# Ones-matmuls of a key tile in two halves of 256 columns, for the tile two steps back

### Which function is being tuned?

```python
q, k = _fq_sym(q * scale, axis=-1), _fq_sym(k, axis=-1)   # 8 bits per row
v = _fq_sym(v, axis=2)
attn = softmax(einsum('bhqd,bhkd->bhqk', q, k))           # 16 heads, 4096 queries, 8192 keys, head width 16
attn = _fq_unsigned(attn, axis=-1)                        # 8 bits, scaled by the row's maximum
out = einsum('bhqk,bhkd->bhqd', attn, v)
...
x = x + out @ Wp + bp                                     # then a recurrent block and a mixture of experts
```

### Which lines change?

`sums` does half of the columns of each of its four matmuls per call: 256 in place of 512, so a key tile takes two calls and eight matmuls. In the usual octets both calls are for step j-2: the first stands between the two `products`, the second behind them, and `pv` of the same tile, which stood between, now follows the second. Before, all 512 columns stood behind the second `products`, for step j-1. In a unit's first octet the order is changed to match, and at the end the last two tiles are closed.

```diff
@@ -565,12 +565,14 @@
                 if part == 1:
                     mm.then_inc(s_ready, 1)
 
-            def sums(oct_no, j):
-
-                pe.wait_ge(exp_done, 2 * (oct_no * OCT + j) + 2 + HALVES)
+            def sums(oct_no, j, half):
+                if half == 0:
+                    pe.wait_ge(exp_done, 2 * (oct_no * OCT + j) + 2 + HALVES)
                 for n in range(SUB):
-                    mm = pe.matmul(ps_o[32 * n:32 * n + VT, :], ones_z[:, :], y[:, j, n * 512:(n + 1) * 512], start=False, stop=False)
-                mm.then_inc(z_done, 1)
+                    mm = pe.matmul(ps_o[32 * n:32 * n + VT, half * 256:(half + 1) * 256], ones_z[:, :],
+                                   y[:, j, n * 512 + half * 256:n * 512 + (half + 1) * 256], start=False, stop=False)
+                if half == 1:
+                    mm.then_inc(z_done, 1)
 
             def pv(oct_no, j, opens, closes):
                 g = j // GRP
@@ -603,38 +605,43 @@
             def between(u, n, j, first, starts):
 
                 if not first:
+                    sums(n if j >= 2 else n - 1, (j - 2) % OCT, 0)
+                elif j < 2:
+                    if not starts:
+                        sums(n - 1, OCT - 2 + j, 0)
+                elif j == 3:
+                    if not starts:
+
+                        pe.wait_ge(pv_copied, u)
+                    pv(n, 0, True, False)
+                    sums(n, 0, 0)
+                    sums(n, 0, 1)
+                elif j == 4:
+                    sums(n, 1, 1)
+                elif j == 5:
+                    sums(n, 2, 1)
+                    sums(n, 3, 0)
+                elif j > 5:
+                    sums(n, j - 2, 0)
+
+            def behind(u, n, j, first, starts):
+
+                if not first:
+                    sums(n if j >= 2 else n - 1, (j - 2) % OCT, 1)
                     pv(n if j >= 2 else n - 1, (j - 2) % OCT, False, False)
                 elif j < 2:
                     if not starts:
+                        sums(n - 1, OCT - 2 + j, 1)
                         pv(n - 1, OCT - 2 + j, False, j == 1)
                 elif j == 3:
-                    if not starts:
-
-                        pe.wait_ge(pv_copied, u)
-                    pv(n, 0, True, False)
+                    pv(n, 1, False, False)
+                    sums(n, 1, 0)
                 elif j == 4:
                     pv(n, 2, False, False)
-                    sums(n, 1)
+                    sums(n, 2, 0)
                 elif j > 4:
+                    sums(n, j - 2, 1)
                     pv(n, j - 2, False, False)
-
-            def behind(u, n, j, first, starts):
-
-                if not first:
-                    sums(n if j else n - 1, (j - 1) % OCT)
-                elif j == 0:
-                    if not starts:
-                        sums(n - 1, OCT - 1)
-                elif j == 3:
-                    pv(n, 1, False, False)
-                    sums(n, 0)
-                elif j == 4:
-                    sums(n, 2)
-                elif j == 5:
-                    sums(n, 3)
-                    sums(n, 4)
-                elif j > 5:
-                    sums(n, j - 1)
 
             def octet(hs, hm, c, o, first):
                 u = unit(hs, c)
@@ -679,9 +686,10 @@
                     pe.wait_ge(n_copied, 1)
             over(pe, octet)
             end = UNITS * NOCT - 1
-            sums(end, OCT - 1)
-            pv(end, OCT - 2, False, False)
-            pv(end, OCT - 1, False, True)
+            for j in (OCT - 2, OCT - 1):
+                sums(end, j, 0)
+                sums(end, j, 1)
+                pv(end, j, False, j == OCT - 1)
 
         @block.scalar
         def _(act):
```

More of the change, by code:

```diff
@@ L605, in between @@
                 if not first:
-                    pv(n if j >= 2 else n - 1, (j - 2) % OCT, False, False)
+                    sums(n if j >= 2 else n - 1, (j - 2) % OCT, 0)
                 elif j < 2:
                     if not starts:
-                        pv(n - 1, OCT - 2 + j, False, j == 1)
+                        sums(n - 1, OCT - 2 + j, 0)
                 elif j == 3:
@@ L614, in between @@
                     pv(n, 0, True, False)
+                    sums(n, 0, 0)
[10 more added lines that the diff above has]
+                    sums(n if j >= 2 else n - 1, (j - 2) % OCT, 1)
+                    pv(n if j >= 2 else n - 1, (j - 2) % OCT, False, False)
+                elif j < 2:
+                    if not starts:
+                        sums(n - 1, OCT - 2 + j, 1)
+                        pv(n - 1, OCT - 2 + j, False, j == 1)
+                elif j == 3:
+                    pv(n, 1, False, False)
+                    sums(n, 1, 0)
                 elif j == 4:
                     pv(n, 2, False, False)
-                    sums(n, 1)
+                    sums(n, 2, 0)
                 elif j > 4:
+                    sums(n, j - 2, 1)
                     pv(n, j - 2, False, False)
-            def behind(u, n, j, first, starts):
-                if not first:
-                    sums(n if j else n - 1, (j - 1) % OCT)
-                elif j == 0:
-                    if not starts:
-                        sums(n - 1, OCT - 1)
-                elif j == 3:
-                    pv(n, 1, False, False)
-                    sums(n, 0)
-                elif j == 4:
-                    sums(n, 2)
-                elif j == 5:
-                    sums(n, 3)
-                    sums(n, 4)
-                elif j > 5:
-                    sums(n, j - 1)
             def octet(hs, hm, c, o, first):
```

### What does the profiler show before the change?

How to read it: one execution, slowest core, us unless ns; L and a number is a source line. 1 busy time by engine, 2 the same in 40 slices (tenths; PEclk the granted TensorE clock), 3 DMA queues, 4 the chain that set the end, 5 groups by cost and what they waited for, 6 DMA issues and landing times. The chain is left out here.

```text
span 8253.6 us, 172634 instructions
## 1 busy us (share of the span) xinstructions
PE 7155.2 (87%) x46660; PEld 1982.4 (24%) x46660; DVE 6006.5 (73%) x9927; ACT 5061.4 (61%) x5034; POOL 4011.6 (49%) x2497
## 2 busy tenths in 40 slices
PE   6773799999999999999999999999999986666666
PEld 4331112222222222222222222222222213323333
DVE  4336899998898989989898898989999203333333
ACT  3441027777777777777777777777777862332222
POOL 0110017676676767667676676767677760000000
PEclk6675569999999999999999999999999996777677
DMA  1221000000101010100000100010000010000000
GB/s 55 71 76 34 13 8 11 14 10 14 16 10 14 10 14 10 16 14 10 14 10 14 16 10 14 10 14 12 14 10 9 9 39 18 16 10 10 10 10 5
DMA packets 570252, 142.98 MB, mean 17 GB/s; under 512 B 437910, under 2 KB 559385, under 8 KB 569242
## 3 DMA queue, kind: packets, MB, share of 16 engines
q1 hardware_dynamic: 570138, 141.87, 9.0%
HBM read 85.35 MB, written 44.04 MB: 16 GB/s over the span
## 5 line engine op out<-in xcount | busy, mean ns | idle before, releaser
L769 DVE TENSOR_REDUCE mx<-ps_a 128x512 f32 (+1 forms) x8192 | 5079.1, 684 | 478.5 <-PE ps_a L555 311.7
L713 ACT ACTIVATE y<-ps_s,scale 128x1024 f32<-128x1024 f32 x4096 | 4349.6, 1110 | 1216.2 <-PE ps_s L563 1208.8
L758 POOL TENSOR_SCALAR p_int<-y 128x2048 f16<-128x2048 f32 x2048 | 3886.3, 1898 | 1797.5 <-ACT y L713 1790.2
L555 PE MATMUL ps_a<-k_max,q_op 48*128 (+1 forms) x8192 | 2883.2, 400 | 130.8 <-DMA q_op<-q_parts_dram 111.2
L563 PE MATMUL ps_s<-q_op,k_sum 54*128 54x512 bf16 x8192 | 2745.8, 388 | 165.6 <-DVE mx L769 52.3
L572 PE MATMUL ps_o<-y,ones_z 128*32 128x512 f32 x16384 | 2200.9, 611 | 0.5 <-ACT y L713 0.5
L563 PEld LDWEIGHTS ps_s<-q_op,k_sum 54*128 54x128 bf16 x8192 | 618.9, 93 | 2961.3 <-ACT y L713 1702.0
L581 PE MATMUL ps_o<-p_int,v_tile 128*32 128x512 f16 x8192 | 829.4, 395 | 15.0 <-POOL p_int L758 14.7
L555 PEld LDWEIGHTS ps_a<-k_max,q_op 48*128 48x128 bf16 x8192 | 641.5, 94 | 401.2 <-issue 371.6
L572 PEld LDWEIGHTS ps_o<-y,ones_z 128*32 128x32 f32 x16384 | 333.6, 108 | 515.3 <-issue 484.4
L581 PEld LDWEIGHTS ps_o<-p_int,v_tile 128*32 128x32 f16 x8192 | 210.2, 93 | 840.7 <-issue 763.4
(11 more groups left out here) (241 smaller groups left out, 3195.3 us busy)
## 6 DMA issues: line engine op xcount, KB each, us to landing
k_sum<-k_sum_dram SPq DMA_DIRECT2D x512, 54.0 KB
k_parts_dram<-k_parts_t SPq DMA_DIRECT2D x96, 128.0 KB
k_sum_dram<-k_parts_t SPq DMA_DIRECT2D x192, 64.0 KB
k_max<-k_parts_dram SPq DMA_DIRECT2D x48, 256.0 KB, 6.1
q_op<-q_parts_dram SPq DMA_DIRECT2D x192, 64.0 KB, 2.2
v_tile<-v_int SPq DMA_DIRECT2D x512, 20.0 KB, 2.1
q_parts_dram<-q_parts_t SPq DMA_DIRECT2D x64, 128.0 KB, 1.9
k_x<-ctx SPq DMA_DIRECT2D x32, 256.0 KB, 2.8
```

What stands on the lines that cost most here:

```text
L555: pe.matmul(ps_a[b % BANKS][:, :], q_op[0:MAX_ROWS, c, qb * P:(qb + 1) * P], k_max[:, h % 2, bass.ds(o * (OCT * P) + kh * 512, 512)], star ...
L713: act.activation(y[:, j, half * (QC // 2):(half + 1) * (QC // 2)], ps_s[:, half, :], ACT.Exp, scale=scale[:, j // GRP, j % GRP:j % GRP + 1 ...
L758: pool.tensor_scalar(p_int[:, j % 4, :], y[:, j, :], 255.0, HALF, ALU.mult, ALU.add).then_inc(rounded, 1)
L769: vec.tensor_reduce(mx[:, qb, bass.ds(o * 2 + kh, 1)], ps_a[(qb * 2 + kh) % BANKS][:, :], AX.X, ALU.max).then_inc(a_reduced, 1)
```

### How fast was the old version?

| | us |
|---|---|
| median of three runs | 8273.41 |
| profiled execution, its own time | 8255.33 |
| its span | 8253.6 |
| TensorE busy | 7155.2 (87%) |
| VectorE busy | 6006.5 (73%) |
| ScalarE busy | 5061.4 (61%) |
| GpSimd busy | 4011.6 (49%) |
| VectorE `mx<-ps_a` L769, busy | 5079.1 |
| its idle time before, of it ended by `ps_a` L555 | 478.5, 311.7 |
| TensorE `ps_o<-y,ones_z` L572, busy (16384 instructions for 8192 matmuls) | 2200.9 |

### Did it help?

The kernel now needs 1.3% less time.

The changed kernel takes 8172.91 us, the median of four runs (8152.93 to 8175.73), against 8273.34 us before (four runs as well): a ratio of 0.9873, 95% interval 0.9856 to 0.9891, 100 us faster. The profiled execution took 8152.93 us, its span is 8151.2 us.

What follows compares the result with a forecast made beforehand. The prediction took VectorE to set the pace in 30 of attention's 32 units, with gains only in its waits on TensorE: 63 + 39 + 10 us, so 8273 - 112 = about 8160 us, range 8080 to 8290.

Steps and rivals of the forecast that it cites:

- in the even stretch nothing is to be won: Middle of an octet: VectorE sets the pace at 0.65 us a reduction, TensorE has about 0.2 us room; no gain.
- The edge of an octet: VectorE's waits at octet edges: a block shorter by about 0.2 us covers most of 0.44 us; estimated 63 us.
- The sizes of the blocks: TensorE's blocks between maxima: 0.33 and 1.00 us become about 0.55 and 0.78 us, with the same columns.
- doubling the instructions costs TensorE little: In TensorE's ones-matmuls: eight weight loads of a set pass in 0.16 us, so twice the count should cost little.
- the forecast's way to a slower kernel: Two 256-column sets take 1.3 us, not 1.0; TensorE becomes the limit, about 8460 us; chance of slower 0.15.
- First octets: First octet of each unit: backlog of ones-matmuls falls from five tiles to four; 1.3 us x 30 = 39 us.
- The last head: Last head, without maxima: the evener blocks may give some 10 us.

### Why the total came out as forecast, and two steps of the sum did not

**Main cause.** The kernel got 100 us faster (8273.34 to 8172.91) because the longest stretch in which TensorE gives VectorE no new score block shrank from 1.00 to 0.78 us. Attention runs in steps of one key tile, eight steps to an octet and eight octets to a unit; in each step VectorE reduces four score blocks, out of three banks. With a 1.00 us block of ones-matmuls it ran dry once per step, for 0.2 us, and a little later TensorE waited 0.2 us for a bank that VectorE still held. A step in the even stretch, the middle of an octet, fell from 2.605 to 2.430 us. TensorE's own work did not shrink. Its maxima matmuls start 0.23, 0.64, 0.42 and 1.32 us apart in such a step before, of which 0.19 us is the wait, and 0.23, 0.88, 0.23 and 1.10 us after: 2.42 us without the wait and 2.44. The waits of its weight loads for VectorE between 1300 and 6500 us (us in total, times, longest), before and after:

```profile
PEld ps_s L563 <- DVE mx L769: 489.0, 1451, 2.8
```

```profile
PEld ps_s L563 <- DVE mx L777: 87.5, 302, 0.8
```

No part of the change does it alone: with the ones-matmuls halved but left in one place the step stayed at 2.610 us, with full width two tiles back at 2.606, and with full width and the two blocks swapped at 2.606. The set spread in whole matmuls, two in each place, was not tried, so whether the half width as such is needed stays open.

Two steps in eight, steps 1 and 5, gained nothing (2.62 us before, 2.65 now). A second set of value matmuls keeps their block at 1.00 us. It also adds about 0.2 us to TensorE's work in them, so they alone would not show that the length of the block is what counts.

**The step that failed: "in the even stretch nothing is to be won".** The prediction divided 18.14 us by 28 reductions, took 0.65 us for VectorE's own pace, and so forecast no gain there. The pace is 0.60 us; the rest was a wait, too small for the timeline to show as one. This stretch brought the largest part of the gain: octets 2 to 6 of a unit went from 21.07 to 20.46 us, 0.61 x 5 x 30 = 92 us. Four of the eight steps of such an octet won 0.175 us each, the other four nothing. That TensorE waited 0.2 us for a bank in the same tile was read as proof that VectorE was the limit. (The gaps that the prediction sets against each other, 0.33 and 0.23 us, give 0.10; the 0.2 comes out of the starts of the matmuls, 0.42 against 0.23 us.) Both engines waited for each other once per tile, at different moments.

**The edge of an octet, forecast at 63 us, brought nothing.** VectorE still waits 0.28 us there (0.27 before), and the last step of an octet and the first of the next took 5.42 us together before and 5.44 now. Measured against eight even steps, an octet had 21.07 - 8 x 2.605 = 0.23 us on top before and has 20.46 - 8 x 2.430 = 1.02 us now; about 0.43 us of that is the two steps whose block stayed at 1.00 us, the rest the two at the edge. The forecast had the block ahead of the edge shrink by 0.2 us. But the maxima on either side of an edge start 1.48 us apart before and 1.43 after (medians of octets 2 to 6), where those around the long block inside the octet went from 1.32 to 1.10. TensorE's first pairs behind the loop's jump come slowly, as its weight loads in the changed kernel show, first at an edge, then in the tile after it.

```profile
3041.32 0.16 PEld L572 LDWEIGHTS ps_o<-y,ones_z 128*32 128x32 f32 x8 [0.26 <-issue]
...
3042.26 0.09 PEld L563 LDWEIGHTS ps_s<-q_op,k_sum 54*128 54x128 bf16 x1 [0.57 <-issue]
3042.49 0.09 PEld L555 LDWEIGHTS ps_a<-k_max,q_op 48*128 48x128 bf16 x1
3042.76 0.09 PEld L563 LDWEIGHTS ps_s<-q_op,k_sum 54*128 54x128 bf16 x1 [0.18 <-DVE mx L777]
...
3045.12 0.09 PEld L563 LDWEIGHTS ps_s<-q_op,k_sum 54*128 54x128 bf16 x1 [0.42 <-issue]
3045.13 0.09 PEld L555 LDWEIGHTS ps_a<-k_max,q_op 48*128 48x128 bf16 x1
```

From the start of the last block (3041.32) to the first score of the next octet it is 0.94 us and not 0.78, and a score and its maxima start 0.23 us apart behind the jump and 0.01 us apart elsewhere. What holds them was not tried.

**The sizes of the blocks were right.** Forecast 0.55 and 0.78 us, measured 0.57 and 0.78. That doubling the instructions costs TensorE little in the block was right too: with the halving alone the set took 1.00 us, so the forecast's way to a slower kernel, 1.3 us for two halves, did not come about. That kernel as a whole was 0.5% slower.

**First octets: forecast 39 us, measured 51.** The first octet of a unit, where ones-matmuls are caught up on, went from 24.25 to 22.55 us on average, 1.70 x 30. Two kernels with the old order, which differ only in when two bulk loads are issued, have 24.25 and 24.70 us, so such a sum is good to some 14 us.

**The last head: forecast 10 us, measured 1.5.** This head has no maxima. From its first to its last exponential it took 318.7 us before and 317.2 after.

**Not foreseen: a part was given back at a DMA.** In 13 units TensorE needs key tiles in octet 1 whose load is issued behind a long chain of others on the DMA queue. Reaching the spot earlier, it waits longer (in one of them 6.54 us for 3.16), and octet 1 grew by 1.22 us on average over the 30 units, 37 us, where without the stop it would have won 0.6 us each. With the bulk loads of that chain issued later in both kernels, the wait is gone and the change is worth 2.1% in place of 1.3%. This stop is also why VectorE's idle time put down to TensorE rose on the page (311.7 to 365.8 us) although the kernel got faster: with the wait gone from both it is 251.8 and 249.0.

The parts of attention add up: -92 - 51 + 37, and -6 from the last octets of the units, make -112 us. The profiled spans differ by 102 us: the blocks behind attention, which the change does not touch, took 1504.7 us in this profile and 1491.0 before, and between 1480.7 and 1504.1 in those of the experiments. So the forecast total, 8160 us, was met by luck: by a gain that was not forecast, in place of one that was and did not come, less a loss that nobody had looked for.

### What carries over to other kernels?

A row of a merged timeline that looks solid can hold a wait in every turn: before calling an engine the limit, compare its shortest start-to-start time with its mean one. Where one engine fills a few buffers for another, the longest stretch without a refill can count as much as the mean load: here cutting the longest piece of other work and spreading the parts paid although no work was removed. When a stretch gets faster, look at what arrives at a fixed time, as a transfer behind a queue of others does: the gain waits there.

### What did the runs show of the hardware?

- A reduction of 128x512 from PSUM is recorded with 0.68 us, yet the next can start 0.60 us after it: the recorded time of one is not its share of a back-to-back stream. The Trainium skill (Perfetto Trace Analysis, "Summary: the profiler window per engine type") says that for VectorE the reported time runs from execution to the acknowledged write. A tail of the one under the start of the next, as in this trace, fits that.
- Four f32 matmuls of 32 columns each over 256 moving columns, behind one another, took half of what those over 512 took: with the halving alone, 1.00 us for two sets as for one of full width.
- The head loop's TensorE code grew by 512 matmuls and weight loads per pass (16 in each of 32 steps), and the instruction queue went from 22 loads of 16 KB to 158, about ten in every later pass over a head where before there were none: the code no longer stayed resident from pass to pass. At the jump back TensorE stood up to 4.0 us (in the kernel before up to 2.5 us, put down to VectorE). The Trainium skill (Runtime: NRT & Kernel Launch, "Instruction fetch mechanics") says that instructions come in blocks of 16 KiB and that a taken branch to a block that is not held must wait for its load. The traces agree in the block size, and the longer wait at the jump fits. The kernel with the halving alone has both the loads and a time 0.5% longer; the part of that which is the loads was not separated.
- Behind the 6.54 us stop TensorE's clock fell. Windows of the changed kernel, ahead of the stop and behind it (us, busy time and instructions by engine, granted clock, DMA share, GB/s):

```profile
3255.00:3266.00 11.00, 11.00 (x128) 3.39 (x120) 10.45 (x18) 9.17 (x10) 8.18 (x5) 1.00 0.47 81
3272.50:3280.00 7.50, 7.36 (x62) 1.91 (x64) 4.81 (x8) 4.22 (x4) 1.90 (x1) 0.67 0.00 1
```

The granted clock is 1.00 ahead of it and 0.67 on average in the 7.5 us behind, a mix of the two levels (1.2 and 2.4 GHz), and a score matmul takes 0.60 us there in place of 0.39. So each such stop costs more than its wait: octet 1 of these units took 29.22 us where its neighbours took 20.46, 8.8 us more.
